# Two-layer attention block: the last exponentials cut by channel halves, residual products between the turns, GpSimd's products and the router's matmuls in other places

**Trace summary.** One profiled execution on the slowest core, in us unless ns is written; L12 is line 12 of the kernel. 1 busy time (PEld: TensorE's weight loads), 2 busy tenths in 40 slices (PEclk: granted clock), 3 DMA queues, 4 the chain that ended last, 5 costly groups with the idle time before them and its releaser, 6 DMA issues.

```text
span 77.4 us, 1855 instructions; the slowest of 8 cores (76.6 to 77.4 us)
## 1 busy us (share of the span) xinstructions
PE 65.0 (84%) x715; PEld 45.3 (59%) x715; DVE 64.3 (83%) x157; ACT 47.0 (61%) x101; POOL 23.8 (31%) x36
## 2 busy tenths in 40 slices
PE   4997978898899999998999996769799999878030
PEld 1334635785478677667688473326696888766010
DVE  0079999899999999995999787977898989866970
ACT  3267369139998609998399907573753079569100
POOL 7330000700599960009991000000000861480000
PEclk9999999999999999999999999999999999999955
DMA  0729899999897100000385979920000000000001
GB/s 0 206 16 250 219 274 297 373 313 373 260 314 293 32 7 8 0 0 8 79 137 103 147 174 143 212 98 0 0 0 0 0 0 8 0 0 0 4 0 68
DMA packets 4442, 8.55 MB, mean 110 GB/s; under 512 B 818, under 2 KB 3538, under 8 KB 4178
## 3 DMA queue, kind: packets, MB, share of 16 engines
q1 hardware_dynamic: 4000, 8.30, 41.0%
q10 hardware_dynamic: 434, 0.14, 0.8%
HBM read 8.29 MB, written 0.16 MB: 109 GB/s over the span
## 4 chain that ended last, share of the span: by engine, by line
PE 57%; DVE 19%; ACT 12%; DMA 4%; issue 4%; DVEq 0%; ACTq 0%
PE bank L591 7%; PE bank L580 5%; DMA lead<-in_lead 4%; PE bank L853 4%; PE bank L629 3%; DVE fwd_even L988 3%; PE bank L882 3%; PE bank L864 3%; PE bank L758 3%; PE bank L705 2%; PE bank L783 2%; PE bank L661 2%; PE bank L847 2%; DVE bwd_even L986 2%; ACT q_heads L452 2%
## 5 line engine op out<-in xcount | busy, mean ns | idle before, releaser
L403 ACT ACT_TABLE_LOAD x6 | 7.7, 1283 | 1.3 <-PEq L1395 1.2
L459 ACT ACTIVATE probs<-bank 128x1024 f32<-128x1024 f32 x6 | 5.7, 1026 | 2.3 <-PE bank L591 2.3
L599 PE MATMUL bank<-still 128*128 128x512 bf16 x15 | 5.8, 555 | 1.1 <-POOL still L328 1.1
L376 POOL TENSOR_TENSOR eu<-eu,fown 128x256 f32<-128x256 f32 x1 | 0.7, 732 | 19.2 <-PE bank L882 19.2
L988 DVE TENSOR_TENSOR_SCAN fwd_even<-numbers,seq 128x256 f32<-128x256 f32 x8 | 5.8, 735 | 0.0
L580 PE MATMUL bank<-consts_bf 128*128 128x256 bf16 (+1 forms) x24 | 5.0, 312 | 0.5 <-ACT k_heads L452 0.5
L1258 DVE TENSOR_TENSOR probs<-bank,wmask 128x1024 f32<-128x1024 f32 x4 | 4.8, 1221 | 0.6 <-PE bank L882 0.6
L986 DVE TENSOR_TENSOR_SCAN bwd_odd<-seq,numbers 128x255 f32<-128x255 f32 (+1 forms) x8 | 5.2, 676 | 0.0
L986 DVE TENSOR_TENSOR_SCAN bwd_even<-seq,numbers 128x255 f32<-128x255 f32 x8 | 5.2, 664 | 0.0
L988 DVE TENSOR_TENSOR_SCAN fwd_odd<-numbers,seq 128x256 f32<-128x256 f32 (+1 forms) x8 | 5.1, 669 | 0.0
L1069 DVE TENSOR_REDUCE row_max<-bank 128x4 f32<-128x1024 f32 x4 | 4.8, 1218 | 0.0
(11 more groups left out here) (247 smaller groups left out, 182.8 us busy)
## 6 DMA issues: line engine op xcount, KB each, us to landing
switch<-in_switch SPq DMA_DIRECT2D x1, 2048.0 KB, 14.8
wmask<-decay_rows SPq DMA_DIRECT2D x1, 2048.0 KB, 15.8
weights<-in_weights SPq DMA_DIRECT2D x1, 1280.0 KB, 18.9
weights<-in_weights SPq DMA_DIRECT2D x1, 768.0 KB, 6.9
weights<-in_weights SPq DMA_DIRECT2D x1, 512.0 KB, 9.4
consts<-in_consts SPq DMA_DIRECT2D x1, 469.5 KB, 8.1
fk<-in_fside SPq DMA_DIRECT2D x1, 256.0 KB, 3.2
x<-in_x SPq DMA_DIRECT2D x1, 256.0 KB, 3.9
```

What stands on the lines that cost most here:

```text
L403: A.add_instruction(mybir.InstLoadActFuncSet(name=nc.get_next_instruction_name(), act_func_set_id=which))
L459: A.activation(probs[:, 2 * u + rp], pair(base + 2 * rp)[:].rearrange("p (b n) -> p b n", b=2), ACT.Exp, scale=D0 ** -0.5).then_inc(s["pro ...
L599: mm(bk(at), still[:, 0:P], still[:], start=True, stop=True)
```

**Timings so far.**

- time of 3 runs: 79.29 us median, 79.27 to 79.57
- the profiled execution: 79.17 us; span of its slowest core 77.4 us (the cores: 76.6 to 77.4)
- busy: TensorE, VectorE, ScalarE, GpSimd: 65.0 us (84%), 64.3 (83%), 47.0 (61%), 23.8 (31%)
- chain that ended last, by engine: TensorE 57%, VectorE 19%, ScalarE 12%, DMA 4%, issue 4%
- granted TensorE clock, mean of each core: 0.972 to 0.993
- the end: the last two adds start at 74.60 us and take 0.61; the output's transfer is issued at 75.24

**Computes.**

```python
x = x + attn0(wkv(x, fside, fside, w, u, cond_512))     # 16 heads of 16, causal softmax, Wo
x = x + ffn0(wkv(...))                                  # router: 2 of 8 experts, then w3, b3
x = x + attn1(wkv(...))                                 # RWKV attention, 32 heads of 8, group norm, gate, Wo
x = x + ffn1(wkv(...))                                  # fp8 quantised linear layer

def wkv(r, k, v, w, u, time_emb):                       # k = v = fside in all four
    tf = sigmoid(sum(time_emb))
    decay = exp(-exp(w)) * (0.5 + 0.5 * tf)
    ek = exp(minimum(k, 30)); ekv = ek * v
    nf, df = scan(ekv), scan(ek)                        # a = a * decay + value, forward in time
    nb, db = reversed_scan(ekv), reversed_scan(ek)      # and backward
    euk = exp(minimum(u + k, 30))
    return sigmoid(r) * (nf + nb - ekv + euk * v) / maximum(df + db - ek + euk, 1e-8) * (0.8 + 0.2 * tf)

# ffn0: logits over the whole of x, expert weights gathered by the top two
logits = x.reshape(b, -1) @ switch_w.T + switch_b
gate, top = top_k(softmax(logits), 2)
out = x + sum_k gate_k * (w2[top_k] @ gelu(w1[top_k] @ xh + b1[top_k]) + b2[top_k])
y = out @ w3.T + b3
```

**Modification.**

- The two exponentials of the last ("narrow") unit split its scores by channel block instead of by pair of banks; PSUM is declared as two tensors of four banks each. The groups are numbered by channel block first, and each turn waits for one copy of ScalarE and one of VectorE.
- `turned_max(1)` stands behind the first column scores, not amid them.
- The residual product of the second output block stands between the two turns back.
- The router's matmuls stand ahead of the identity products of the second wkv numerator; the residuals of the third layer stand ahead of and behind the expert's second layer.
- GpSimd starts its products of the second layer after the scans of layer 2 (one scan sooner), and its product `fwds[0] * rec[2]`, with the clearing of `vm` behind it, waits for `b2s`.
- The decay factor takes three dependent operations instead of four, the first two not waiting for the second exponential.
- The last matmuls signal by output block, and the output leaves in two halves, by SyncE's and ScalarE's queues.

```diff
-GROUPS = [(0, 0), (1, 0), (0, 1), (1, 1)]
+GROUPS = [(0, 0), (0, 1), (1, 0), (1, 1)]
...
-        bank = [ctx.enter_context(nc.psum_tensor(f"bank{i}", [P, 1024], F32)) for i in range(0, 8, 2)]
+        bank = [ctx.enter_context(nc.psum_tensor(f"bank{i}", [P, 2048], F32)) for i in range(0, 8, 4)]
...
 # SyncE
-            sp.dma_start(d["out"], out[:]).then_inc(s["out_left"], 16)
+            sp.dma_start(d["out"][:, 0], out[:, 0]).then_inc(s["out_left"], 16)
...
 # GpSimd
             G.tensor_tensor(eu[:, 2, 0], eu[:, 2, 1], fk[:], ALU.mult).then_inc(s["eukv"], 1)
+            pool.wait_ge(s["b2s"], 1)
             pool.wait_ge(s["rec"], 2)
             pool.wait_ge(s["eukv"], 2)
             G.tensor_tensor(eu[:, 2, 1], fwds[0][:, 1], rec[:, 2], ALU.mult).then_inc(s["rec_used"], 1)
...
 # ScalarE
-            A.activation(tf, csum, ACT.Exp, scale=-1.0)
+            A.activation(tf, csum, ACT.Exp, scale=-1.0).then_inc(s["tf"], 1)
...
-            exponentials(2)
+            act.wait_ge(s["st_full"], len(ST_UNITS))
+            for kb in range(NB):
+                A.activation(probs[:, 4 + kb].rearrange("p r (b n) -> p (r b) n", b=2),
+                             bank[1][:].rearrange("p (g n) -> p g n", g=RG)[:, :, T * kb:T * kb + T],
+                             ACT.Exp, scale=D0 ** -0.5).then_inc(s["probs"], 1)
...
+            act.wait_ge(s["out_ready"], NB)
+            act.dma_start(d["out"][:, 1], out[:, 1]).then_inc(s["odd_left"], 16)
+            act.wait_ge(s["odd_left"], 16)
...
 # TensorE
-                pe.wait_ge(s[("zaug", "zaug_odd")[kb]], 2)
+                pe.wait_ge(s["zaug"], kb + 1)
+                pe.wait_ge(s["zaug_odd"], kb + 1)
...
-            column_scores(0, (3, 1, 0, 2), turned_in, lambda: turned_max(1))
+            column_scores(0, (3, 1, 0, 2), turned_in)
+            turned_max(1)
...
-            for rp in range(2):
-                pe.wait_ge(s["probs"], 5 + rp)
-                for kb in range(NB):
+            for kb in range(NB):
+                pe.wait_ge(s["probs"], 5 + kb)
+                for rp in range(2):
                     weighted_narrow(GROUPS.index((kb, rp)))
             turn(0)
             turn(1)
-            for o in range(NB):
-                mm(bk(SUM_BANK[o])[:, 0:T], ident, x[:, o], start=True, stop=False)
+            mm(bk(SUM_BANK[0])[:, 0:T], ident, x[:, 0], start=True, stop=False)
             turn_back(0)
+            mm(bk(SUM_BANK[1])[:, 0:T], ident, x[:, 1], start=True, stop=False)
             turn_back(1)
...
-            pe.wait_ge(s["probs"], 6)
-            pe.wait_ge(s["eukv"], 2)
-            second_num(0, 0)
-            pe.wait_ge(s["num_scans2"], 1)
-            second_num(0, 1)
-            second_num(1, 0)
-
...
             last.then_inc(s["lg_full"], 1)
 
-            second_num(0, 2).then_inc(s["num_sum2"], 1)
-            second_num(1, 1)
-            pe.wait_ge(s["in_consts"], 16)
+            pe.wait_ge(s["probs"], 6)
+            pe.wait_ge(s["eukv"], 2)
+            second_num(0, 0)
+            pe.wait_ge(s["num_scans2"], 1)
+            second_num(0, 1)
             pe.wait_ge(s["lgr"], 1)
             mm(bk(1)[:, 0:E], const("ones"), lgr[:], start=True, stop=True).then_inc(s["logit_full"], 1)
-            second_num(1, 2).then_inc(s["num_sum2"], 1)
+            second_num(0, 2).then_inc(s["num_sum2"], 1)
+            second_num(1, 0)
+            second_num(1, 1)
...
-            third_residual(0)
...
-            third_residual(1)
+            second_num(1, 2).then_inc(s["num_sum2"], 1)
...
+            third_residual(0)
             pe.wait_ge(s["bd2"], 1)
...
+            third_residual(1)
             for k in range(NB):
                 pe.wait_ge(s["ffn"], k + 1)
...
-            last.then_inc(s["last_full"], 1)
+                    if k == NB - 1:
+                        last.then_inc(s["last_full"], 1)
...
 # VectorE
+            dve.wait_ge(s["tf"], 1)
+            link(V.tensor_scalar(tf, tf, 2.0, 2.0, ALU.mult, ALU.add))
+            link(V.reciprocal(dfac, tf))
             dve.wait_ge(s["decays"], 1)
-            link(V.tensor_scalar(tf, tf, 1.0, None, ALU.add))
-            link(V.reciprocal(csum, tf))
-            link(V.tensor_scalar(dfac, csum, 0.5, 0.5, ALU.mult, ALU.add))
-            link(V.tensor_scalar(dec, dw, dfac, None, ALU.mult))
+            link(V.scalar_tensor_tensor(dec, dfac.to_broadcast([P, 2 * LAYERS]), 0.5, dw, ALU.add, ALU.mult))
...
-            scans(2, 0, False)
+            scans(2, 0, False).then_inc(s["front_scans"], 1)
             dve.wait_ge(s["own_padded"], 1)
-            scan(3, 0, False, 0).then_inc(s["front_scans"], 1)
+            scan(3, 0, False, 0)
...
-            dve.wait_ge(s["last_full"], 1)
-            for k in range(NB):
-                last = V.scalar_tensor_tensor(out[:, k], bk(k)[:, 0:OWN], oscale, x3[:, k], ALU.mult, ALU.add)
-            last.then_inc(s["out_ready"], 1)
+            for k in range(NB):
+                dve.wait_ge(s["last_full"], k + 1)
+                V.scalar_tensor_tensor(out[:, k], bk(k)[:, 0:OWN], oscale, x3[:, k], ALU.mult,
+                                       ALU.add).then_inc(s["out_ready"], 1)
```

More of the change, by code:

```diff
@@ L240, in build @@
         masked = probs[:, 0:4]
-        bank = [ctx.enter_context(nc.psum_tensor(f"bank{i}", [P, 1024], F32)) for i in range(0, 8, 2)]
+        bank = [ctx.enter_context(nc.psum_tensor(f"bank{i}", [P, 2048], F32)) for i in range(0, 8, 4)]
         def bk(i):
-            return bank[i // 2][:, 512 * (i % 2):512 * (i % 2) + 512]
+            return bank[i // 4][:, 512 * (i % 4):512 * (i % 4) + 512]
         def pair(i):
-            return bank[i // 2]
+            return bank[i // 4][:, 512 * (i % 4):512 * (i % 4) + 1024]
         def mat(name):
@@ L458, in exponentials @@
                 for rp in range(2):
-                    A.activation(probs[:, 2 * u + rp], pair(base + 2 * rp)[:].rearrange("p (b n) -> p b n", b=2),
+                    A.activation(probs[:, 2 * u + rp], pair(base + 2 * rp).rearrange("p (b n) -> p b n", b=2),
                                  ACT.Exp, scale=D0 ** -0.5).then_inc(s["probs"], 1)
@@ L522, in _ @@
                 A.activation(gel[:, k].rearrange("p (b t) -> p b t", b=NB),
-                             pair((4, 0)[k])[:].rearrange("p (b t) -> p b t", b=NB)[:, :, 0:T], ACT.Gelu,
+                             pair((4, 0)[k]).rearrange("p (b t) -> p b t", b=NB)[:, :, 0:T], ACT.Gelu,
                              bias=ew[:, k, DH:DH + 1]).then_inc(s["gel"], 1)
@@ L573, in _, with scores @@
             mm = nc.tensor.matmul
-            def scores(dst, kind, kb, base, left, right, masked_at, order, ready, amid=lambda: None):
+            def scores(dst, kind, kb, base, left, right, masked_at, order, ready):
                 n = 2 * P if kind == "wide" else P
@@ L584, in scores @@
                 for b, (c, e) in enumerate(blocks):
-                    if b == 1:
-                        amid()
                     for part in range(n // P):
@@ L646, in turned_max, with column_scores @@
                 last.then_inc(s["mt_full"], 1)
-            def column_scores(u, order, ready, amid=lambda: None):
+            def column_scores(u, order, ready):
                 kind, kb, base = ST_UNITS[u]
@@ L653, in column_scores @@
                 scores("st_full", kind, kb, base, lambda rows, e, c: ke[rows, e, c, keys],
-                       lambda rows, e, c: qe[rows, e, c, tokens], LATER_TURNED, order, ready,
-                       amid)
+                       lambda rows, e, c: qe[rows, e, c, tokens], LATER_TURNED, order, ready)
             def weighted_wide(n):
@@ L668, in weighted_narrow @@
                     last = mm(bk(n)[32 * j:32 * j + 32, P:T], vaug[:, 1, 8 * kb + 4 * rp + j],
-                              probs[:, 4 + rp, rr, P * (2 * kb + e):P * (2 * kb + e) + P], start=False, stop=True,
+                              probs[:, 4 + kb, rp, T * rr + P * e:T * rr + P * e + P], start=False, stop=True,
                               tile_position=(0, 32 * j))
@@ L1013, in _ @@
             scan(0, 1, True, 0).then_inc(s["bwd_den0"], 1)
-            V.tensor_scalar(gain, csum, -0.2, -0.8, ALU.mult, ALU.add)
+            V.tensor_scalar(gain, dfac, -0.4, -0.8, ALU.mult, ALU.add)
             dve.wait_ge(s["ek"], NB)
@@ L1068, in take @@
                 def take(rp):
-                    V.reduce_max(wide_max(kb, rp), pair(base + 2 * rp)[:].rearrange("p (g e t) -> p g e t", g=2, e=2),
+                    V.reduce_max(wide_max(kb, rp), pair(base + 2 * rp).rearrange("p (g e t) -> p g e t", g=2, e=2),
                                  axis=X).then_inc(s["max_done"], 1)
@@ L1077, in take @@
                     V.reduce_max(narrow_max(rp),
-                                 pair(base + 2 * rp)[:].rearrange("p (g k e t) -> p g k e t", g=2, k=NB, e=2),
+                                 pair(base + 2 * rp).rearrange("p (g k e t) -> p g k e t", g=2, k=NB, e=2),
```

(2 more changed lines are left out.)

**Outcome.** The kernel now needs 1.1% more time.

| | before | after |
|---|---|---|
| time, median of 20 runs each | 79.27 us (79.01 to 80.24) | 80.34 us (79.32 to 82.23) |
| the profiled execution | 79.17 us, longest span 77.4 | 80.13 us, longest span 77.5 |
| the cores' spans in it | 76.6 to 77.4 us | five at 75.4 to 75.7, three at 77.0 to 77.5 |
| launch less its longest span, median | 1.80 us | 2.67 us |

The changed kernel takes 1.0109 times as long as the one before, 95% interval 1.0087 to 1.0131; the forecast was 77.8 us. The times in the tables are medians of all executions; the ratios, spans and counts of cores leave out those in the slow state (6 of these 20; without them the changed kernel's median is 80.12 us). The 1.80 us are of 13 executions of the kernel before that stood beside the experiments.

A forecast was written before the change was run, and what follows sets the result against it. It took TensorE to bound the kernel where the change acts, with stretches in which VectorE must answer first. Terms of 0.2 + 0 + 1.2 + 0.1 = 1.5 us less gave 77.8 us, range 77.0 to 78.8.

The forecast's parts named there:

- the turns: At the first turn, ScalarE and VectorE copy both inputs together, so ScalarE's second copy, 0.39 us, leaves the chain.
- These two cancel: New wait of about 0.4 us after the later maxima, against ScalarE's copy of 0.39 us off the chain: 0 us.
- The strongest way to a slower kernel: Maxima wait 0.6 us, quotients still slow, router gain only 0.5 us, expert sum held 0.7 us: near 79.8 us; slower 0.07.
- The start: At the start, one of four dependent small VectorE operations leaves the chain, running beside ScalarE's second exponential: 0.2 us gained.
- The maxima turned later: After the first column scores, VectorE's addition of maxima begins about 0.6 us later; TensorE newly waits about 0.4 us.
- The router: Six residual products, 1.30 us, go behind the router's; quicker VectorE quotients bring the router's sum about 1.2 us sooner.
- The late product of GpSimd: GpSimd's product, 1.26 us, waits until about 49.7 and meets a VectorE scan, in spare time before the expert sum.
- The end: At the end, splitting the last signal and the output transfer gives perhaps 0.1 us, estimated from two adds taking 0.61 us.

**Why the prediction was wrong.**

The forecast was 77.8 us, and the changed kernel took 80.34, against 79.27 before. **The main cause: the second of the two turns waits for two semaphores in the changed kernel, and with that extra wait instruction TensorE's third fetch of 16 KB of instructions falls 12 us late on about three cores in ten (33 of 112 by their spans, three of eight in the profiled execution), where TensorE then stands still, 0.9 to 1.9 us on those three.** With one semaphore for the second turn, and all else as changed, the kernel took 77.53 us, no core of 48 was late (late is a span over 76.25 us, where most take 75.1 to 75.9), and the ratio to the kernel before was 0.977 (0.9713 to 0.9827). With one semaphore for the first turn only it took 79.79 us, and 28 of 72 cores were late. Both kernels have the same number of instructions. So one wait instruction is worth about 2.6 us here: 1.85 us in the longest span (77.45 less 75.6) and 0.7 us between that span and the launch's time (2.67 less 1.97).

**The step that failed** is that of the turns: "exponentials by channel halves let ScalarE and VectorE copy both inputs of the first turn together", set against the later maxima with "These two cancel". It counted what the copies cost on the chain and gave the second semaphore, which the same edit brings to each turn, no price. What it costs is the late fetch, and the sum had no term for it; nor had it one for the time between the longest span and the end of the launch, which grew from 1.80 to 2.67 us. The strongest way to a slower kernel was named wrongly too: slow quotients and a held-up expert sum, neither of which came.

Point by point, on a core without the wait:

- **The start, 0.2 us.** From the landing of the first input to the first scan it was 1.77 us (4.13 to 5.90) before and 1.43 us (3.84 to 5.27) after: 0.34 us. That the input itself landed 0.29 us sooner on the core compared is not the change's doing.
- **The maxima turned later, a new wait of 0.4 us.** It was 0.45 us, for the addition at 28.25 us. Counted from the first scan this addition began 0.24 us later than before, not 0.6, so the size of the wait came out right with a wrong number on the way to it.
- **The turns.** Before, the first turn began 29.95 us after the first scan (35.85 less 5.90), after it 30.12 us (35.39 less 5.27). The wait for the maxima is nearly given back, but not because a copy left the chain, as was forecast: VectorE's first copy (0.43 us) stands there in its place. It starts sooner, behind 16 narrow products of TensorE instead of 24. The first scan and the first turn before, then the same two after:

```profile
5.90 0.69 DVE fwd_even L988
...
35.85 1.09 PE bank L678 x8
```

```profile
5.27 0.69 DVE fwd_even L994
...
35.39 1.06 PE bank L684 x8
```

- **The router, 1.2 us.** Counted from the first scan, the mask product began 38.78 us later (44.68) before and 37.61 us later (42.88) after: 1.17 us. The reason was right too: the two quotients took 1.08 us in place of 2.31, since only the first of them met a product of GpSimd. The Trainium skill, page "SBUF — State Buffer", section "SBUF: two separate sides", says that a VectorE operation with two SBUF inputs and a GpSimd operation that reads SBUF take turns at a shared port pair, the other fully blocked meanwhile. The trace agrees: a pair of quotients takes 0.74 us with GpSimd idle, and 1.08 us when a product of GpSimd runs over the first 0.46 us of it.
- **The late product of GpSimd.** It met a scan, which took 1.31 us for 0.68. VectorE had nearly the time to spare: the expert sum began 1.37 us after TensorE's last group of matmuls did (49.67 less 48.30), for 1.26 us before (51.36 less 50.10), so it costs 0.1 us.
- **The end, 0.1 us.** The first half of the output leaves 0.27 us ahead of the second. With the output in one transfer the time was 79.69 us, not more, so the split shows no gain; with late cores in both kernels the comparison says no more than that.
- **The sum.** The spans without a wait are 75.4 to 75.7 us against 76.6 to 77.4 before. The forecast of 1.5 us less is about what the kernel does on such a core, and what the whole launch does (79.10 to 77.53) once the second turn waits once.

**The rest of the loss.** Of the 1.07 us by which the launch became longer, the longest span explains little (77.45 for 77.3 us): the late fetch takes back what the moves had gained. Most is between the longest span and the launch's time: 2.67 us for 1.80. With one wait for the second turn it was 1.97 us; but in the kernel before, an extra wait at the first turn raised it to 2.51 us with no span longer. The cause is not the second output transfer (2.60 us without it), and a program of 1475 instructions can be free of the extra time (1.78 and 1.83 us in two of four executions with one wait for each turn). The traces point at a sixth fetch of 16 KB, which starts behind the span. Of the eleven executions that were profiled, one of each kernel, eight show it on one to seven of their cores; there the launch took 2.24 to 2.90 us more than the longest span, and its time is each time the landing of the last such fetch less 0.24 to 0.25 us (in the changed kernel the landing is at 80.38 us of its core's span and the time is 80.13). The other three, the kernel before, the same with the extra wait, and the changed kernel with one wait for each turn, show none, and the launch took 1.76 to 1.81 us more. No run took the sixth fetch away by itself, so this cause is read from the traces and not shown by an experiment. Why an extra wait makes it more frequent is open.

**What stays open in the main cause.** That the fetch is late, where TensorE then stops, and that it takes the second turn's extra wait are shown for the changed kernel. By what mechanism is not, nor whether another instruction at that place would do the same, nor whether the wait would do it without the moves. In the changed kernel the late fetch comes with the 2 MB transfer into `wmask` nearly done, which suggests that it stands behind it. Against this, with that transfer issued 2 us later (at 37.6 us, when a timely fetch has begun) the time was 82.46 us and half of the cores were late, and on one core the late fetch came 6.5 us ahead of the transfer's last packets. The Trainium skill, page "Runtime: NRT & Kernel Launch", section "Instruction fetch mechanics", says that an engine's program comes in blocks of 16 KiB that its sequencer asks for while it executes, and that the cost of crossing such a boundary is "mostly hidden". The trace agrees on the size (packets of 16 KB, five to a span). On the cost it agrees, by their spans, for 79 of 112 cores of the changed kernel, and not for the 33 others.

**What to carry to other kernels.**

When only some cores of a launch are slow and the slowest counts, compare a slow core with a fast one of the same execution before comparing kernels: an idle stretch released by nothing, inside a run of equal instructions, points at instruction fetch, and the DMA view by stretches shows when the fetch came. Where work of two engines must be awaited together, let both count up one semaphore, so that the waiting engine needs one wait: here that was worth 2.6 us. A forecast from rows of one core can hold for most cores and be wrong for the launch, so price what an edit does to the instruction stream, or widen the range by the wait that a late fetch costs.

**What the runs showed of the hardware that was not expected.**

- A fetch of 16 KB of TensorE's instructions took 0.9 to 2.0 us once started, but the third started at 36.2 us on some cores and at 48.4 us on another, in one execution of one program (the changed kernel).
- A sixth fetch can come behind the span. In all eight profiled executions that show one, the launch's time is its last landing less 0.24 to 0.25 us; without one the launch took 1.76 to 1.81 us more than the longest span.
- An extra wait instruction at the second turn instead of the first made the launch 2.3 us longer (79.79 us for 77.53, both programs of 1474 instructions).
- After standing still for the same 1.88 us, in one execution of the kernel with the later `wmask` transfer, TensorE kept its full clock on one core (span 77.6 us) and was granted 0.50 on another (79.0 us). With 2.15 us and 0.50 a third core took 79.6 us, 4.1 more than core 0 beside it (75.5).
